# Attention scores formed twice, the second time with the keys on the partitions, with the stacks of heads sent through DRAM

## What was changed

The psT buffer, the transposes of probabilities and their copies go. Each head's scores are formed a second time, with k_stack stationary and q_stack moving, on top of a "seed" that ScalarE writes into PSUM from a transposed uint8 mask; two more rows of the stack carry the negated row maxima. ScalarE takes the exponential from PSUM straight into pT, four slots after the first scores. VectorE still takes the maxima from the first scores; its mask-added tile is not used. Row sums are formed by GpSimd additions and a matmul with ones, and VectorE inverts and spreads them. The q and k stacks go through a DRAM buffer. ScalarE's evictions stand ahead of its exponentials in a slot; copies of v, the layer norm, the mask tiles and the upper halves of the attention output move from VectorE to ScalarE, and the lower halves to GpSimd. The tiles to which the result of wo is added, tokens 1 to 3, share one buffer. The table of work by slots is new.

```diff
-MASKED = -1e15
+MASKED = -2.0 ** 50
...
-        to_add = [tile[:, t] for t in range(TT - 2)] + [spare[:, 0], spare[:, 1]]
+        spare = sb("spare", [P, D])
+        to_add = [tile[:, 0], spare[:], spare[:], spare[:]]
-        psT = ps("psT", [P, 2, T])
+        psX = ps("psX", [P, 2, T])
+        LAG = 4
...
+            def take_to_dram(n, kind, g):
+                is_k = int(kind == "k")
+                wait_apart(sp, qk_evac, n_qk(n, g, is_k))
+                for j in range(G):
+                    wait_apart(sp, stacked[j], 32 * (n_group(n, g) - 2))
+                to = stacks[g % 2, is_k]
+                twice = to[0:BLK:2] if is_k else to[0:2]
+                sp.dma_start(twice.rearrange("b p t -> p b t"),
+                             stage[0][:].bitcast(F32).unsqueeze(1).to_broadcast([P, 2, T])).then_inc(staged, 16)
+                sp.dma_start(to[1 if is_k else 2], stage[1][:].bitcast(F32)).then_inc(staged, 16)
+            def stack_head(n, h):
+                j, g = h % G, h // G
+                if j == 0:
+                    wait_apart(sp, staged, 32 * n_qk(n, g, 1))
+                wait_apart(sp, st_full, n_tile(n, h, TT - 1) - TT * G)
+                head = slice(j * HD, (j + 1) * HD)
+                sp.dma_start(q_stack[:MROW, j].bitcast(F32), stacks[g % 2, 0, :, head]).then_inc(stacked[j], 16)
+                sp.dma_start(k_stack[:MROW, j].bitcast(F32), stacks[g % 2, 1, :, head]).then_inc(stacked[j], 16)
+            def maxima_rows(n, h):
+                j = h % G
+                wait_apart(sp, nm_turned, n_head(n, h))
+                for half in range(2):
+                    to = q_stack[MROW + half:MROW + half + 1, j].bitcast(F32).rearrange("p (b q) -> p b q", b=G)
+                    sp.dma_start(to, nm_rows[half * (HD // 2)::HD].bitcast(F32)).then_inc(nm_in[j], 16)
...
+                else:
+                    wait_apart(pool, x1_stored[k - 1], 16 * (n + 1))
+                pool.dma_start(to_add[k], x[n, k * P:(k + 1) * P]).then_inc(xres_loaded[k], 16)
...
+            def sums(n, h, pair):
+                j = h % G
+                wait(pool, exp_done, n_tile(n, h, 2 * pair + 1))
+                done = (n * H + h) * (TT - 1)
+                if pair == 0:
+                    wait(pool, r_full, n_group(n, h // G) - 1)
+                    nc.gpsimd.tensor_tensor(psumP[:, j], pT[:, j, 0], pT[:, j, 1], ALU.add).then_inc(psumP_done, 1)
+                else:
+                    wait(pool, psumP_done, done + 1)
+                    nc.gpsimd.tensor_tensor(psumP[:, j], psumP[:, j], pT[:, j, 2], ALU.add).then_inc(psumP_done, 1)
+                    wait(pool, psumP_done, done + 2)
+                    nc.gpsimd.tensor_tensor(psumP[:, j], psumP[:, j], pT[:, j, 3], ALU.add).then_inc(psumP_done, 1)
+            def lower_half(n, g):
+                wait(pool, a_hi, n_group(n, g))
+                nc.gpsimd.tensor_tensor(aT[1][:, g], rmat[:, g % 2], aT[0][:, g].bitcast(F32), ALU.subtract).then_inc(a_done, 1)
...
-            def transposes(n, h, pair):
-                wait(pe, exp_done, n_tile(n, h, 2 * pair + 1))
-                wait(pe, t_evac, n_pair(n, h, pair) - 1)
-                for qt in (2 * pair, 2 * pair + 1):
-                    for kt in range(TT):
-                        mm = nc.tensor.transpose(psT[:, qt % 2, kt * P:(kt + 1) * P],
-                                                 prob[:, qt, kt * P:(kt + 1) * P], ident[:])
-                mm.then_inc(t_full, 1)
...
+            def scores_turned(n, h, pair):
+                j = h % G
+                if pair == 0:
+                    wait(pe, nm_in[j], 32 * n_group(n, h // G))
+                for kt in (2 * pair, 2 * pair + 1):
+                    wait(pe, seeded, n_tile(n, h, kt))
+                    nc.tensor.matmul(psX[:, kt % 2], k_stack[:, j, kt * P:(kt + 1) * P], q_stack[:, j],
+                                     start=False, stop=True, skip_group_check=True).then_inc(st_full, 1)
...
+            def values(n, g, pair, masked):
+                wait(pe, mt_done, n_mt(masked, 1))
+                wait(pe, exp_done, n_tile(n, G * g + G - 1, 2 * pair + 1))
+                wait(pe, v_evac, n_tok(n, 2 * pair + 1))
...
+            def row_sums(n, g, b):
+                out = bank(b)
+                wait(pe, psumP_done, (n * H + G * (g + 1)) * (TT - 1))
+                for j in range(G):
+                    mm = nc.tensor.matmul(out[j * HD:(j + 1) * HD], ones[:], psumP[:, j], start=True, stop=True,
+                                          skip_group_check=True)
...
                 for slot, h, half in slots():
                     if cur:
                         scores(i, h, half)
+                    of = lagged(slot, i, prev, cur)
+                    if of:
+                        scores_turned(*of)
...
-            def exponentials(i, h, pair):
-                for qt in (2 * pair, 2 * pair + 1):
-                    wait(act, max_done, n_tile(i, h, qt))
-                    nc.scalar.activation(prob[:, qt], prob[:, qt], ACT.Exp, bias=nbias[:, h % 2, qt:qt + 1], scale=-1.0,
-                                         accum_out=rsum[:, qt, h:h + 1]).then_inc(exp_done, 1)
-            def keep_transposed(n, h, pair):
+            def exponentials(n, h, pair):
                 g, j = h // G, h % G
-                wait(act, t_full, n_pair(n, h, pair))
-                if j == 0 and pair == 0:
-                    wait(act, av_full, n_group(n, g) - 1)
-                out = pT[:, j, :, 2 * pair * P:(2 * pair + 2) * P].rearrange("p k (q c) -> p q k c", q=2)
-                nc.scalar.activation(out, psT[:].rearrange("p q (k c) -> p q k c", k=TT), ACT.Copy).then_inc(t_evac, 1)
+                for kt in (2 * pair, 2 * pair + 1):
+                    wait(act, st_full, n_tile(n, h, kt))
+                    if kt % 2 == 0:
+                        wait(act, av_full, n_av(n, g, pair) - 2)
+                        wait(act, psumP_done, (n * H + h - G + 1) * (TT - 1))
+                    nc.scalar.activation(pT[:, j, kt], psX[:, kt % 2], ACT.Exp).then_inc(exp_done, 1)
+            def seeds(n, h, pair):
+                for kt in (2 * pair, 2 * pair + 1):
+                    wait(act, exp_done, n_tile(n, h, kt) - 2)
+                    nc.scalar.activation(psX[:, kt % 2], maskT[:, kt], ACT.Copy, scale=MASKED).then_inc(seeded, 1)
+            def maxima_upper(n, h):
+                wait(act, max_done, n_tile(n, h, TT - 1))
+                wait(act, nm_turned, n_head(n, h) - 1)
+                nc.scalar.activation(nm_cols[:, :, 0], nmax[:], ACT.Copy).then_inc(nm_hi, 1)
...
+            def upper_half(n, g):
+                wait(act, a_scaled, n_group(n, g))
+                if g == 0:
+                    wait(act, wo_full, n_tok(n, 0) - 1)
+                nc.scalar.activation(aT[0][:, g], rmat[:, g % 2], ACT.Copy).then_inc(a_hi, 1)
...
+            def keep_mask(n, pair):
+                wait(act, seeded, n_tile(n - 1, H - 1, 2 * pair + 1))
+                wait(act, mt_full, n_mt(n, pair))
+                nc.scalar.activation(maskT[:, 2 * pair:2 * pair + 2].rearrange("p k (c t) -> p k c t", t=TT),
+                                     psC[:].bitcast(BF16).rearrange("p (k t c) -> p k c t", k=2, t=TT),
+                                     ACT.Copy, scale=1.0 / MASKED).then_inc(mt_done, 1)
...
+                elif kind == "v":
+                    wait(act, v_full, n_tok(n, k))
+                    wait(act, av_full, n_av(n, 0, k // 2) - 2)
+                    nc.scalar.activation(v[:, k], lin[b][:], ACT.Copy).then_inc(v_evac, 1)
...
+                    for kind, *what in ON_ACT.get(slot, []):
+                        work(kind, what, slot, i, prev, cur, nxt)
+                    of = lagged(slot, i, prev, cur)
+                    if of:
+                        if cur and not prev and slot == LAG:
+                            act.wait_ge(w_split, 4)
+                            act.wait_ge(bo_ready, 1)
+                        exponentials(*of)
+                    of = lagged(slot + 1, i, prev, cur) if slot < 31 else (i, H - 2, 0) if cur else None
+                    if of:
+                        seeds(*of)
+                    if cur and half == 1:
+                        maxima_upper(i, h)
...
             def maxima(i, h, pair):
                 for qt in (2 * pair, 2 * pair + 1):
-                    if qt % 2 == 0:
-                        wait(dve, t_full, n_pair(i, h, pair) - 2)
                     wait_apart(dve, s_full, n_tile(i, h, qt))
-                    nc.vector.tensor_tensor_reduce(prob[:, qt], psS[:, qt % 2], maskb[:, qt], -SCALE, 3e38, ALU.add, ALU.min,
-                                                   nbias[:, h % 2, qt:qt + 1]).then_inc(max_done, 1)
+                    nc.vector.tensor_tensor_reduce(unused[:, qt % 2], psS[:, qt % 2], maskb[:, qt], -1.0, 3e38, ALU.add, ALU.min,
```

(206 more changed lines are left out.)

406 lines of the change are left out of this document (187 added, 219 removed), and 3 rows, old and new, of the table ADDED.

## What the kernel has to compute

```python
q = split_heads(layernorm(x) @ Wq + bq); k = split_heads(ctx @ Wk + bk); v = split_heads(ctx @ Wv + bv)
scores = einsum('bhqd,bhkd->bhqk', q, k) / sqrt(32)
attn = softmax(where(mask, -1e15, scores), axis=-1)
a = einsum('bhqk,bhkd->bhqd', attn, v)            # heads joined again
x = x + tanh(g_xattn) * (a @ Wo + bo)
x = x + tanh(g_ffn) * ffn(layernorm(x))           # one expert per batch, chosen from its last token
```

## Baseline

| | before |
|---|---|
| time, median of 3 (range) | 2863.61 us (2859.39 to 2865.98) |
| profiled execution, its own time / its span | 2866.24 us / 2864.7 us |
| PE (TensorE matmul) busy over the span | 2718.9 us, 95% |
| PEld (TensorE weight load) busy | 2119.0 us, 74% |
| ACT (ScalarE) busy | 2013.9 us, 70% |
| DVE (VectorE) busy | 1780.6 us, 62% |
| POOL (GpSimd) busy | 373.8 us, 13% |
| stretch 600 to 1600 us (attention, steady) | PE 962.4, ACT 780.8, DVE 621.6, POOL 135.1 us busy; clock 0.99 |
| stretch 1600 to 1950 us (where attention ends) | PE 298.9 of 350 us busy; clock 0.93 |

### One profiled run, no edit

The page is one execution under the profiler, slowest core; times in us unless marked ns, Lnnn a source line. Parts: engine busy times, 40 slices in busy tenths (PEclk is TensorE's granted clock), DMA queues, the critical chain, the costliest instruction groups (busy, mean ns, idle before and its releaser), DMA issues. The chain is left out here.

```text
span 2864.7 us, 51001 instructions
## 1 busy us (share of the span) xinstructions
PE 2718.9 (95%) x15264; PEld 2119.0 (74%) x15264; DVE 1780.6 (62%) x3832; ACT 2013.9 (70%) x3481; POOL 373.8 (13%) x487
## 2 busy tenths in 40 slices
PE   6899999999999999999999999958999999999999
PEld 5676776777767777777677776637888888888887
DVE  5566656666566565665666656547666766676664
ACT  5777878777778787877777777736555655565553
POOL 1011111111111111111111111111110011001110
PEclk9999999999999999999999999979999999999999
DMA  5233323333333233332433333323323332333231
GB/s 157 68 89 104 104 73 104 91 99 93 82 106 98 82 93 98 92 103 66 115 84 96 92 88 95 86 77 126 107 89 137 108 107 88 134 108 110 88 130 47
DMA packets 139064, 280.13 MB, mean 98 GB/s; under 512 B 37248, under 2 KB 37248, under 8 KB 138816
## 3 DMA queue, kind: packets, MB, share of 16 engines
q1 hardware_dynamic: 116688, 206.78, 24.0%
q0 software_dynamic: 22256, 72.12, 8.5%
HBM read 144.55 MB, written 33.55 MB: 62 GB/s over the span
## 5 line engine op out<-in xcount | busy, mean ns | idle before, releaser
L532 DVE CUSTOM_DVE_ANT_0 a_prob<-a_psS,a_maskb 128x512 f32<-128x512 f32 x1024 | 666.5, 689 | 684.1 <-PE a_psS L344 654.3
L465 ACT ACTIVATE a_prob<-a_prob,a_nbias 128x512 f32<-128x512 f32 x1024 | 732.0, 717 | 111.0 <-DVE a_nbias L532 96.3
L474 ACT ACTIVATE a_pT<-a_psT 128x1024 f32<-128x1024 f32 x512 | 523.4, 1022 | 113.8 <-PE a_psT L352 109.8
L352 PE MATMUL a_psT<-a_ident,a_prob 128*128 128x128 f32 x4096 | 543.1, 276 | 55.3 <-ACT a_pT L474 53.7
L352 PEld LDWEIGHTS a_psT<-a_ident,a_prob 128*128 128x128 f32 x4096 | 472.2, 142 | 135.1 <-ACT a_pT L474 72.5
L344 PE MATMUL a_psS<-a_k_stack,a_q_stack 96*128 96x512 f32 x1024 | 373.5, 443 | 20.9 <-DMA a_k_stack<-a_k_st_lo 13.0
L363 PE MATMUL a_psC<-a_pT,a_v 128*32 128x512 f32 x2048 | 234.8, 599 | 7.1 <-ACT a_pT L474 7.1
L862 PE MATMUL f_lin<-f_xnT_hi,f_w_hi 128*128 128x512 f32 x512 | 200.0, 391 | 13.3 <-DVE f_w_lo L1072 13.3
L862 PE MATMUL f_lin<-f_hT_hi,f_w_hi 128*128 128x512 f32 x512 | 204.7, 400 | 0.0
L862 PE MATMUL f_lin<-f_hT_hi,f_w_lo 128*128 128x512 f32 x512 | 200.0, 391 | 0.0
L862 PE MATMUL f_lin<-f_xnT_lo,f_w_hi 128*128 128x512 f32 x512 | 199.8, 390 | 0.0
(11 more groups left out here) (147 smaller groups left out, 4643.4 us busy)
## 6 DMA issues: line engine op xcount, KB each, us to landing
f_raw<-in_L_ffn_W SPq DMA_DIRECT2D x128, 512.0 KB, 5.7
a_q_stack<-a_q_st_hi SPq DMA_DIRECT2D x512, 64.0 KB, 2.0
a_k_stack<-a_k_st_hi SPq DMA_DIRECT2D x512, 64.0 KB, 2.0
a_tile<-in_x POOLq DMA_DIRECT2D x96, 256.0 KB, 4.2
a_tile<-in_ctx POOLq DMA_DIRECT2D x64, 256.0 KB, 2.9
a_q_stack<-a_q_st_lo SPq DMA_DIRECT2D x256, 64.0 KB, 2.0
a_k_stack<-a_k_st_lo SPq DMA_DIRECT2D x256, 64.0 KB, 2.0
f_base<-x SPq DMA_DIRECT2D x16, 1024.0 KB, 5.6
```

The costliest lines, as they stand in the source:

```text
L352: mm = nc.tensor.transpose(psT[:, qt % 2, kt * P:(kt + 1) * P], prob[:, qt, kt * P:(kt + 1) * P], ident[:])
L465: nc.scalar.activation(prob[:, qt], prob[:, qt], ACT.Exp, bias=nbias[:, h % 2, qt:qt + 1], scale=-1.0, accum_out=rsum[:, qt, h:h + 1]).the ...
L474: nc.scalar.activation(out, psT[:].rearrange("p q (k c) -> p q k c", k=TT), ACT.Copy).then_inc(t_evac, 1)
L532: nc.vector.tensor_tensor_reduce(prob[:, qt], psS[:, qt % 2], maskb[:, qt], -SCALE, 3e38, ALU.add, ALU.min, nbias[:, h % 2, qt:qt + 1]).th ...
```

## A guess before measuring

It took TensorE to set attention's pace, with ScalarE limiting the gain to about 3.43 us a slot: 2864 us less 92 us, plus 12 us at the end, gave 2784 us, range 2705 to 2885.

## Measured

Change in run time: +11.8%.

The changed kernel takes 3199.46 us (median of 5 runs, 3184.68 to 3203.20) against 2863.39 us (median of 5 runs of the kernel before): a ratio of 1.118, 95% interval 1.115 to 1.120. The profiled execution is the shortest of the five, with a span of 3183.1 us.

What follows compares the result with a forecast made beforehand.

Steps and rivals of the forecast that it cites:

- the sum: Whole kernel: 2864 us, less 92 us gained in attention's slots, plus 12 us lost at the end, giving 2784 us.
- TensorE alone would go to 3.34 us a slot: Attention: fewer transposes against added score matmuls, row sums and mask transposes take TensorE from 3.61 to about 3.34 us.
- the forecast saving: Attention, per slot: TensorE's time falls from 3.61 to about 3.34 us, or 138 us over 512 slots.
- ScalarE is nearly full and limits the gain to 3.43 us: Attention: ScalarE's work is 3.2 us in a 3.34 us slot, so about 3.43 us a slot, gaining 92 us.
- The way to a slower kernel: Attention: seed, scores and exponential, with ScalarE's evictions and GpSimd's sums, hold slots at 3.7 us, 2922 us; slower 0.18.
- GpSimd fits: Attention, per batch: GpSimd's 48 additions plus 8 others at 1.286 us take 72 of about 110 us, barely around slots 0-6.
- The end costs 12 us: End of attention: the shared-buffer chain and the lag's added drain slots lose about 12 us.
- The chain on the shared buffer: End of attention: three token tiles sharing one buffer chain load, bias, wo and store, part of about 12 us lost.

## Review

### Why the prediction was wrong

It forecast 2784 us (2705 to 2885); the measured time was 3199 us, ratio 1.118, slower. Attention has 512 slots; in a slot TensorE forms two tiles of first scores, and "steady attention" is a stretch of 1000 us in the profile (600 to 1600 us before, 700 to 1700 us in the other runs).

**The main cause.** The step that failed is the one that isn't in the sum: it priced the engines and gave the way of the q and k stacks through DRAM no price at all. In the changed kernel ScalarE and VectorE write q and k into one buffer in SBUF (the stage), SyncE sends it to DRAM, and each head's stacks are loaded from there. With the writes of the stage to DRAM left out (and all waits for them), the kernel took 3010 us; with the loads from DRAM left out too, 2888 us: 311 of the 336 us by which the change is slower. By part: 34 us for ScalarE's wait for the landing of the stage (with a constant tile sent in its place 3165 us), 155 us for the writes, of which 53 us go when SyncE no longer waits ahead of them for VectorE's part of q and k (3112 us), and 121 us for the loads. The order of these steps is ours; the same wait of SyncE without the writes cost nothing (3012 us), so the parts don't simply add.

The DMA engines were not full: their share of steady attention was 0.36, before it was 0.33 with the heads stacked from SBUF. Two things can make the stacks late, and no run separates them. One is lead. Before, the buffer of a head was free as soon as its only scores were formed, and a load had about seven slots until the next use. Now a buffer is held until the second scores, four slots later, and the load has two to three slots, with the stages and the rows of maxima in the same list. This is read from the code, and no run restored the lead. The other is the traffic itself: a 256 KB tile of ctx, loaded by another engine, landed in 2.9 us before, in 5.6 with only the writes left out, and in 2.9 with the loads left out too, though the share of the DMA engines was then 0.26 and 0.13.

**What a wait costs twice.** TensorE's waits in 1000 us of steady attention are 131 us (1000 less 869 busy), 0.55 us a slot. Busy time a slot also grew, to 3.63 us, where the kernel without DMAs for the stacks takes 3.39. The granted clock was 0.93 against 0.97, and 0.99 before. If all work went by the clock, that would make about 3.54 of 3.39 (an estimate, 3.39 x 0.97 / 0.93); the rest isn't explained. The clock has two levels, 1.2 and 2.4 GHz, and it was low in stretches with gaps: 0.67 in the 70 us behind the last scores, where TensorE is busy for 30. There four matmuls behind a wait of 4.74 us take 2.05 us, and four of the same shapes without a wait, 9 us later, take 1.10:

```profile
2195.74 2.05 PE L540 MATMUL a_lin<-a_wo_hi,a_aT_hi 128*128 128x512 f32 x4 [4.74 <-POOL a_aT_lo L425]
2204.68 1.10 PE L540 MATMUL a_lin<-a_wo_hi,a_aT_hi 128*128 128x512 f32 x4
```

The Trainium skill, "TensorE: Matmul & The Clock Gate", section "HAM oscillation — how this bites in real kernels", describes waits for DMAs that let the clock fall, so that the next tiles start at the low one. The trace agrees in that the matmuls behind the gap are the slow ones, 2.05 against 1.10 us; this wait is for GpSimd.

**TensorE alone would go to 3.34 us a slot.** Missed by size. Without the DMAs for the stacks a slot takes 3.59 us, hardly less than the 3.61 of before. Its busy time is 3.39 us, where 3.47 - 0.27 = 3.20 was meant (3.47 is the busy time of a slot before, 0.27 the forecast saving). Sizes: the row sums take 0.13 us a slot and not 0.06 (37.3 us in 278 slots: each of these fp32 matmuls stands in the trace twice, as those of the values do, so there is one a slot and not half a one), the first scores 0.76 and not 0.73, the values 0.49 and not 0.45, the products of the linear layers, which the sum took as unchanged, 1.86 and not 1.70, with as many matmuls a slot, a clock of 0.97 in place of 0.99 and the products split over the slots in another way (groups overlap, so these don't add up exactly). The second scores, 0.67, came under their 0.73. Left over are waits of 0.20 us a slot, mostly for VectorE's maxima (37.7 us in 1000). Swapping eight transposes for two matmuls was worth little even with no DMA in the way.

**ScalarE is nearly full and limits the gain to 3.43 us.** The sizes were right, 0.597 us for an exponential and 0.609 for a seed against an estimated 0.597, and the conclusion was wrong for the changed kernel. With the seeds, a third of ScalarE's busy time, left out, it took 3195 us. ScalarE was busy for 66% of steady attention in the change, and 77% with the stack DMAs left out. The order of its work does cost something there: 27 of TensorE's 37.7 us of waits for maxima go back to one mask tile a batch that ScalarE converts behind exponentials and seeds.

**The way to a slower kernel.** The prediction's rival was that the loop of seed, scores and exponential on ScalarE would hold every slot, 2922 us. It had the direction and the wrong mechanism: without the seeds the time stayed at 3195 us.

**GpSimd fits.** It did: an addition took 1.28 us, and ScalarE waited for it about 4 us in 1000. Its own longest wait was for TensorE (138.8 us, for the row sums of the group before), then for ScalarE's exponentials (56.7) and for its loads and stores (about 90).

**The end costs 12 us.** Missed by size, 29.6 us behind the last scores, and another 15.1 us came before the first ones, which the sum didn't have. Neither comes from the steady stack DMAs: with these left out the end still costs 29.5 us and the start 13.4, while the 512 slots are only 22.4 us shorter than before. That is why even this kernel, 2888 us, isn't faster. The chain on the shared buffer is there as forecast. Between two tokens GpSimd sits idle 2.00 us until the store has landed, then 2.44 us until the load has, and the bias and the result of wo follow:

```profile
2205.93 0.54 POOL L375 DMA_DIRECT2D x<-a_spare  x1 [3.34 <-DVE a_spare L796]
2208.47 0.54 POOL L362 DMA_DIRECT2D a_spare<-in_x  x1 [2.00 <-DMA x<-a_spare]
2211.45 1.26 POOL L371 TENSOR_TENSOR a_spare<-a_spare,a_bo_row 128x512 f32<-128x512 f32 x1 [2.44 <-DMA a_spare<-in_x]
2213.86 0.56 POOL L375 DMA_DIRECT2D x<-a_spare  x1 [1.15 <-DVE a_spare L796]
```

### What to carry to other kernels

Price every DMA that a change puts on the way of an operand, as a latency against its lead: from when its buffer comes free to its next use, with all that stands ahead of it in the issuing engine's list. The mean share of the DMA engines doesn't tell: here it was 0.36, and the stacks through DRAM cost 311 us. A second use of a buffer shortens that lead; how much of the cost that was here isn't shown. Where two engines look nearly full, leaving out one engine's work shows quickly whether it limits anything; here a third of ScalarE's busy time was worth 4 us of 3199. Where one buffer is written by an engine and drained by a DMA, look whether the eviction that refills it stands ahead of work that others wait for; here that wait was worth 34 us. A second buffer, or another place for the eviction, wasn't tried.

### What the runs showed of the hardware

- A stationary operand of 96 x 128 read with a stride of four elements loads in 315 ns; contiguous it took 191 ns before, in the same matmul, and the contiguous one of the second scores (98 x 128) takes 199 ns in the changed kernel. Mean duration of the matmul itself: 470 against 442 ns, at a clock of 0.93 against 0.99. What the stride costs the kernel wasn't tried alone. After, then before:

```profile
L483 PEld LDWEIGHTS a_psS<-a_k_stack,a_q_stack 96*128 96x128 f32 x478 | 132.5, 315 | 123.1 <-issue 98.2 <-DVE a_nmax L773 18.4
L493 PEld LDWEIGHTS a_psX<-a_q_stack,a_k_stack 98*128 98x128 f32 x480 | 93.2, 199 | 86.6 <-issue 46.1 <-DMA a_q_stack<-a_nm_rows 22.7 <-ACT a_psX L661 9.2
```

```profile
L344 PEld LDWEIGHTS a_psS<-a_k_stack,a_q_stack 96*128 96x128 f32 x554 | 85.1, 191 | 20.2 <-DVE a_nbias L532 12.3 <-issue 8.0
```

- Rows of maxima, two transfers of 2 KB a head, became late behind stages of 768 KB: VectorE waited 77.7 us of 1000 for them, and 12.1 us with the stages left out. The Trainium skill, "DMA: Bandwidth & Descriptors", section "Issuing engines are not separate DMA queues", says that DMAs of all issuing engines run on the same 16 DMA engines and interleave. By that section, issuing the stages from another engine would save only issue time. SyncE's wait ahead of them would also leave its list, which was worth 53 us here; no run tried another engine.
- ScalarE writes a 128x512 tile from uint8 into PSUM in 0.609 us, and takes an exponential from PSUM, without bias and row sum, in 0.597 us; with both, from SBUF, it was 0.718 us.
